# ScalarE rounds one step later in the experts, and three extra products near the end

### What is the reference?

```python
# N = 1024 tokens, D = 128, F = 512, E = 8, capacity = 160 per expert and choice
for k in range(TOP_K):                       # TOP_K = 2
    ...                                      # pos: place of the token in its expert
    disp = zeros((E, capacity, D)).at[eid, pos_c].add(where(valid, x_flat, 0))
    gate = silu(einsum('ecd,efd->ecf', disp, wi_gate))
    up = einsum('ecd,efd->ecf', disp, wi_up)
    expert_out = einsum('ecf,edf->ecd', gate * up, wo)
    out = out + where(valid, ew * expert_out[eid, pos_c], 0)
x = x + out
```

### What does the change do?

ScalarE's rounding of hT in the loop over the steps: before, step i rounded the product of step i, after its activation; now step i rounds the product of step i - 1, at the same place. The wait for hT and the wait that guards the reuse of hT_hi move with it. The order of all else is as it was. On TensorE, three matmuls of 128 columns, whose results nobody reads, are put in front of the matmuls that bring back the last expert's result; they write a PSUM bank that is overwritten afterwards.

```diff
@@ -751,11 +751,13 @@
                     a.activation(sg[:, i % 2, :], ps[:, GATE[i % 2], 0:SLOTS], ACT.Silu) \
                         .then_inc(S["sg_ok"], 1)
                 expert_steps(2 * i, (("hi", dispatch_hi), ("out", out_by_d), ("weigh", weigh)))
-                if e < LAST:
-                    act.wait_ge(S["h_ok"], i + 1)
-                    if e >= 2:
-                        act.wait_ge(S["oT_ps"], e - 1)
-                    a.copy(hT_hi[:, e % 2, f, :], hT[:, i % 2, :]).then_inc(S["h_hi_ok"], 1)
+                if 1 <= i <= LAST * FC:
+
+                    was, f = divmod(i - 1, FC)
+                    act.wait_ge(S["h_ok"], i)
+                    if was >= 2:
+                        act.wait_ge(S["oT_ps"], was - 1)
+                    a.copy(hT_hi[:, was % 2, f, :], hT[:, (i - 1) % 2, :]).then_inc(S["h_hi_ok"], 1)
                 expert_steps(2 * i + 1, (("hi", dispatch_hi), ("out", out_by_d), ("weigh", weigh)))
                 if i in HI_AT:
                     late_hi(HI_AT[i])
@@ -1376,6 +1378,9 @@
                 expert_steps(2 * i + 1, (("rows", dispatch), ("by_row", by_row)))
 
             pe.wait_ge(S["h_ok"], E * FC)
+
+            for i in range(3):
+                mm(ps[:, BACK[-1], 0:P], split_w(0, 0, 0)[:, 0:P], split_w(0, 0, 1)[:, 0:P], start=True, stop=True)
             pe.wait_ge(S["eo_ok"], NT * E)
             pe.wait_ge(S["to_token_ok"], 2 * NT)
             for i in range(B // 2):
```

### What does the profiler show before the change?

The page is one execution under the profiler, slowest core; times in us unless marked ns, Lnnn a source line. Parts: engine busy times, 40 slices in busy tenths (PEclk is TensorE's granted clock), DMA queues, the critical chain, the costliest instruction groups (busy, mean ns, idle before and its releaser), DMA issues.

```text
span 227.5 us, 5171 instructions
## 1 busy us (share of the span) xinstructions
PE 199.1 (88%) x1571; PEld 168.9 (74%) x1571; DVE 154.5 (68%) x653; ACT 148.9 (65%) x505; POOL 126.4 (56%) x181
## 2 busy tenths in 40 slices
PE   6688798999998787999999979969898998999870
PEld 6576676887877685887877847747687898999860
DVE  1433867648989688777777779477276867896025
ACT  3558945769947747968969787544367777876400
POOL 4383337467885978965647666645701455555500
PEclk9889999999997999999999999995999999999997
DMA  5998800120304013040000000020161400010035
GB/s 159 333 348 199 234 1 3 61 79 3 140 0 154 12 39 115 12 141 25 4 0 23 3 25 4 23 59 3 47 177 30 143 24 21 18 31 20 20 113 171
DMA packets 18182, 17.16 MB, mean 75 GB/s; under 512 B 2909, under 2 KB 13728, under 8 KB 18156
## 3 DMA queue, kind: packets, MB, share of 16 engines
q1 hardware_dynamic: 15276, 13.81, 19.7%
q0 software_dynamic: 1520, 1.98, 3.0%
q10 hardware_dynamic: 1360, 1.05, 1.4%
HBM read 11.94 MB, written 5.15 MB: 75 GB/s over the span
## 4 chain that ended last, share of the span: by engine, by line
PE 47%; DVE 17%; issue 13%; ACT 11%; DMA 5%; POOL 4%; POOLq 1%; SPq 0%; ACTq 0%; DVEq 0%
PE ps L1073 7%; PE ps L1154 6%; PE ps L1245 6%; PE ps L1075 5%; PE ps L1074 5%; PE ps L1177 4%; PE ps L1163 3%; DVE hT L1046 3%; DMA qkw_sb<-k_w 2%; ACT sg L751 2%; ACT p_sb L641 2%; POOL dispatched_rows L555 2%; DVE s_sb L827 2%; DMA y_sb<-pairs 2%; PE ps L1138 2%
## 5 line engine op out<-in xcount | busy, mean ns | idle before, releaser
L641 ACT ACTIVATE p_sb<-s_sb,smin 128x128 f32<-128x128 f32 x128 | 49.9, 398 | 2.6 <-DVE smin L827 2.6
L564 POOL TENSOR_TENSOR p_sb<-p_sb,sinv 128x512 f32<-128x512 f32 x32 | 34.1, 1066 | 28.8 <-DVE sinv L836 28.7
L827 DVE CUSTOM_DVE_ANT_0 s_sb<-ps,causal 128x128 f32<-128x128 f32 x128 | 29.4, 286 | 14.0 <-PE ps L1154 13.9
L620 ACT COPY qk_sb<-ps 128x512 f32<-128x512 f32 x32 | 18.7, 586 | 23.0 <-PE ps L1075 22.6
L641 ACT ACTIVATION_READ_ACCUMULATOR p_sb<-s_sb,smin 128x1 f32 x128 | 24.9, 194 | 0.0
L1073 PE MATMUL ps<-xnT_lo,qkw_hi 128*128 128x256 f32 x64 | 21.4, 335 | 2.7 <-DVE xnT_lo L805 1.5
L582 POOL DMA_INDIRECT pairs<-eo,dsp x15 | 15.3, 1020 | 15.1 <-ACT eo L740 12.0
L555 POOL DMA_INDIRECT dispatched_rows<-rows,slot x16 | 17.0, 1062 | 8.7 <-issue 6.5
L1177 PE MATMUL ps<-pT_sb,v_sb 128*64 128x128 f32 x256 | 21.0, 285 | 0.1
L1163 PE MATMUL ps<-ident,p_sb 128*128 128x128 f32 x128 | 19.6, 276 | 1.1 <-POOL p_sb L564 1.1
L1046 DVE TENSOR_TENSOR hT<-ps,sg 128x324 f32<-128x324 f32 x28 | 13.8, 494 | 9.9 <-ACT sg L751 9.7
(11 more groups left out here) (188 smaller groups left out, 556.9 us busy)
## 6 DMA issues: line engine op xcount, KB each, us to landing
w_raw<-wgT SPq DMA_DIRECT2D x8, 256.0 KB, 2.8
w_raw<-wuT SPq DMA_DIRECT2D x8, 256.0 KB, 3.2
w_raw<-wdT SPq DMA_DIRECT2D x8, 256.0 KB, 4.3
dispatched_rows<-blank SPq DMA_DIRECT2D x3, 438.8 KB
pairs<-blank SPq DMA_DIRECT2D x1, 1024.0 KB, 9.0
dsp<-dispatched_rows SPq DMA_DIRECT2D x6, 164.5 KB
x_sb<-x SPq DMA_DIRECT2D x4, 128.0 KB, 4.9
vw_sb<-v_w SPq DMA_DIRECT2D x1, 512.0 KB, 6.9
```

The costliest lines, as they stand in the source:

```text
L564: g.tensor_tensor(p_sb[:, n % 4, :, :], p_sb[:, n % 4, :, :], sinv[:, n % 4, :].unsqueeze(2).to_broadcast([P, GH, T]), ALU.mult) \
L641: last = a.activation(p_sb[:, n % 4, h, :], s_sb[:, n % 2, h, :], ACT.Exp, bias=smin[:, n % 4, h:h + 1], scale=-1.0, accum_out=ssum[:, n % ...
L827: last = v.tensor_tensor_reduce(out=s_sb[:, n % 2, h, :], in0=ps[:, SC[n % 3], h * T:(h + 1) * T], in1=causal[:, :], scale=S_SCALE, scalar ...
```

### How long did it take before?

| | us |
|---|---|
| time, median of 3 runs | 228.53 (226.78 to 231.46) |
| profiled execution, its own time | 229.22 |
| its span | 227.5 |
| TensorE busy | 199.1 (88%) |
| VectorE busy | 154.5 (68%) |
| ScalarE busy | 148.9 (65%) |
| GpSimd busy | 126.4 (56%) |

### What was predicted before the run?

The prediction took TensorE to bound the experts, except where ScalarE's waits for VectorE's product kept it waiting. From 228.5 us it took off 2.0 us and added 0.3 us for VectorE: 226.8 us, range 224.5 to 229.3 us.

### Did it help?

Faster: a run takes 1.0% less time than it did.

| | before | after |
|---|---|---|
| time, median of 20 runs each | 230.28 us (226.78 to 234.06) | 227.82 us (225.33 to 232.39) |
| ratio, 95% interval | | 0.9897 (0.9865 to 0.9929) |
| profiled execution, span | 227.5 us | 227.3 us |
| busy TensorE, VectorE, ScalarE | 199.1, 154.5, 148.9 us | 199.0, 155.3, 149.8 us |

The change makes the kernel faster by 1.0%, about 2.4 us. A ratio compares only the faster runs of each kernel, those within 1.5% of its fastest, while a median is over all of its runs, so the two can differ. The two profiled spans don't show it, since the stretch in front of the experts, which the change doesn't touch, took longer in the execution profiled after. So the experts are measured by themselves: from A, the start of the second step's first gate product, to B, the start of the first product with h_last (the last expert's down projection), both on TensorE.

The account below looks back on a forecast made before the run.

Parts of the forecast that it names:

- TensorE bounds the experts and was kept waiting in places: In the experts: TensorE is the limit except when kept waiting; 170 to 175 us holds about 1.4 us of stall.
- at most 3.5 us of its waits could go: TensorE in the experts: the change can reach waits of 1.7 us for hT and 1.8 us for oT.
- 2 us of them come back and VectorE loses 0.3 us: In the experts: 2 of 3.5 us return; VectorE loses about 0.3 us because the rounded half is ready later.
- the products fit in the gap and cost nothing: TensorE before the last products: three products at 0.15 us each fit a 0.65 us gap and cost nothing.
- a gain in the experts reaches the end whole: End of the kernel: it follows the last scatters, which follow the experts, so a gain there arrives whole.
- The way to slower: Experts: VectorE stands about 1 us per expert for the rounding, falls behind; some 3 us net lost, giving 231.5 us.
- The predicted time of 226.8 us: Whole kernel: 228.5 us less 2.0 us gained plus 0.3 us lost; chance of staying within 2% 0.85.

### Why was the prediction right, and which of its terms was too small?

**The cause.** In the experts ScalarE's activation, VectorE's product of the same step and ScalarE's rounding of that product formed a ring, and the roundings of late weights on ScalarE and their low halves on VectorE were added to that ring one behind the other. That made TensorE wait. Rounding the product of the step in front cuts the ring: the experts' stretch on TensorE, from the second step's first gate product to the last expert's first down product, went from 47.88 to 45.19 us, 2.69 us less, and the kernel from 230.28 to 227.82 us, ratio 0.9897 (0.9865 to 0.9929).

Two pairs of runs show it. With the rounding moved alone, without the three products, the stretch was 44.94 and 45.20 us in two executions; with the three products alone it was 47.89 and 47.87 us. And with the late weights left out of the loop and the rounding in its old place it was 44.79 us; moving the rounding then gave only 0.30 us more (44.49 us), where two executions of one kernel differ by up to 0.26 us. So about nine tenths of the 2.69 us, or all of it, are there only because late weights lengthen the ring. Where TensorE fell behind fits it: in stretches of 5 us counted from that first gate product, it started 28 matmuls before and 36 after from 5 us on, 29 and 37 from 25 us on, and as many, within one, once the last rounding of a late weight was past. Whether the roundings on ScalarE or the low halves on VectorE weigh more no run separates, as both were left out together.

**How it looks in one step.** The timeline of the kernel before, ScalarE (ACT), VectorE (DVE) and TensorE (PE), with the idle time of an engine and its releaser in brackets:

```profile
170.69 0.68 DVE L976 TENSOR_TENSOR w_later<-w_raw,w_later 128x512 fp32r<-128x512 f32 x1
171.29 0.49 DVE L1046 TENSOR_TENSOR hT<-ps,sg 128x324 f32<-128x324 f32 x1
...
171.81 0.46 ACT L758 CAST hT_hi<-hT 128x324 fp32r<-128x324 f32 x1 [1.01 <-DVE hT L1046]
...
171.83 0.41 PE L1073 MATMUL ps<-dT_lo,w_hi 128*128 128x324 f32 x1 [0.21 <-DVE hT L1046]
172.18 0.62 ACT L655 CAST w_later<-w_raw 128x512 fp32r<-128x512 f32 x1
172.70 0.43 ACT L751 ACTIVATE sg<-ps 128x324 f32<-128x324 f32 x1
173.03 0.42 ACT L725 COPY oT<-ps 128x324 f32<-128x324 f32 x1
...
173.51 0.54 PE L1350 MATMUL ps<-ident,oT 128*108 128x128 f32 x3 [0.53 <-ACT oT L725]
```

VectorE first makes a late low half and then the product; ScalarE stands idle 1.01 us for that product, rounds it, rounds a late weight, and only then does the next activation and the copy oT, for which TensorE waits 0.53 us. The same place after the change:

```profile
171.96 0.45 ACT L760 CAST hT_hi<-hT 128x324 fp32r<-128x324 f32 x1
172.31 0.62 ACT L655 CAST w_later<-w_raw 128x512 fp32r<-128x512 f32 x1
172.34 0.68 DVE L978 TENSOR_TENSOR w_later<-w_raw,w_later 128x512 fp32r<-128x512 f32 x1
...
172.96 0.44 ACT L751 ACTIVATE sg<-ps 128x324 f32<-128x324 f32 x1
...
173.85 0.43 ACT L725 COPY oT<-ps 128x324 f32<-128x324 f32 x1 [0.45 <-PE ps L1077]
```

ScalarE rounds without waiting, the two late pieces run at the same time (172.31 and 172.34 us), and the copy oT waits for TensorE instead of TensorE for it.

By the Trainium skill, page "PSUM — Partial Sum Buffer", section "Engine vs sequencer instructions", the queues of ScalarE and VectorE are strictly first in, first out. The trace agrees: in the kernel before, the late weight's rounding and the activation behind it started only behind the rounding of hT, for which ScalarE had stood idle for 1.01 us.

**The steps of the prediction.**

- That TensorE bounds the experts and was kept waiting in places, shown by 27 matmuls in one stretch of 5 us against 37 in another: right. The stall was read as ten matmuls, 1.4 us, in that one stretch. Set against the same part of the work after the change it was eight (28 against 36), and a second place of the same size (29 against 37), 20 us later, was not looked at.
- That at most 3.5 us of its waits could go (1.7 us for hT, 1.8 us for oT): right as a bound. 0.5 us for hT were left and none for oT; 3.0 us of the waits went and 2.69 us of the stretch. These are waits of TensorE's weight loads; by the waits of its matmuls, 1.0 and 0.2 us, the bound would have been too low.
- That 2 us of them come back and VectorE loses 0.3 us, 1.7 us net: the direction was right and the size too small by 1.0 us. The wait on VectorE for the rounded half exists (3.9 us, 11 times), but it cost nothing that a run shows. With the late weights left out it grew to 6.4 us in the kernel with the moved rounding, and the stretch was still 0.30 us shorter than with the old place. So no run shows the 0.3 us, and the 2 us were an estimated share of 3.5 us, where 2.7 us came back. The prediction named the rounding of a late weight only as one of the things that come earlier, and not that almost all of the gain hangs on it.
- That the products fit in the gap and cost nothing: right. They took 0.53 us, and the last 48 products began 3.38 us after the last expert's first down product with them and 3.42 to 3.43 us after it without. From that down product to the end of the span it was 15.9 to 16.4 us in three executions with the products and 16.0 to 16.4 us in five without. The times are less sharp: with the products added alone the ratio to the kernel before was 1.0099 (1.0038 to 1.0159) in a first comparison and 1.0003 (0.9923 to 1.0084) in a second.
- That a gain in the experts reaches the end whole: right. From the last expert's first down product to the end of the span it was 16.4 us before and after.
- The way to slower, VectorE falling behind where it was busy for 4.76 of 5 us: it did not happen. In the 5 us that begin 35 us behind the second step's first gate product it was busy for 4.76 us before and 4.78 us after, and TensorE started 38 matmuls in both.
- The predicted time of 226.8 us was 1.0 us below the measured 227.82 us, although the gain was larger than forecast: over 20 runs the kernel before is at 230.28 us, not at the 228.53 us of the first three. The start was 1.75 us too low and the gain 0.76 us too small (1.7 against 2.46 us), and the two errors partly cancel. That the time came out so near is in part luck.

**What stays open.** Moving the rounding alone measured 0.9809 (0.9739 to 0.9878) in time, somewhat more than its 2.7 us in the experts (1.2%) and than the full change (0.9897). The two were not timed side by side, and the intervals overlap. Their stretches are 45.20 and 45.19 us, and the products are at the very end, where no row shows that they cost anything; the stretch in front of the experts, which differs from execution to execution, is the likely place, but that is argued and not shown.

### What carries over to other kernels?

Where two engines hand one tile back and forth within a step (activation here, product there, rounding here again), put the second visit of the first engine behind its work for the next step, if the consumer has a step of slack: then extra work on both runs side by side instead of one behind the other. Look for it where the bounding engine starts fewer instructions in one stretch than in another of the same loop; here that was 27 against 37 in 5 us. The most that can be won is told by the bounding engine's waits for the two others, on TensorE those of the weight loads too: 3.5 us here, of which 2.69 us came. To compare such stretches before and after, count them from the same instruction and not from the start of the span. A wait that appears on an engine with slack is no loss until the bounding engine's own waits grow.

### What did the hardware show that was not expected?

The stretch in front of the experts differs by 6 us between executions, though its instructions are the same: the second step's first gate product, on TensorE, began at 162.59, 163.19, 164.09, 165.70, 167.42, 167.44, 167.48 and 168.63 us in the eight traces. TensorE's granted clock goes with it, roughly: its mean over the span was 0.964 to 0.976 in the four that came to this product by 165.70 us and 0.942 to 0.950 in the other four. This is its row in 40 slices (tenths of full speed) of the shortest, the rounding alone:

```profile
PEclk9999999999999889999999999998899999999996
```

and of the longest, the products alone:

```profile
PEclk9999999999999589999999988995599999999997
```

The clock has two levels, 1.2 and 2.4 GHz, and a 5 is a slice almost wholly at the lower one. The longest has three such slices (14, 28 and 29, that is 75.5 to 81.3 and 156.9 to 168.5 us), the shortest none; in both the granted clock is 1.00 in each stretch of 5 us from that gate product on, up to 45 us behind it. Why an execution falls to the lower level in one place and another does not, no run here was made to tell. The experts' stretch itself, from that product to the last expert's first down product, repeated within 0.3 us (45.19, 44.94 and 45.20 us with the rounding moved; 47.88, 47.89 and 47.87 us with it in its old place). So a gain of 1% is read from the bounds of the stretch that changed sooner than from whole times.
